# Diagonal squares in split fp32r with GpSimd's help, and another order of the first chunk's loads and weights

## Chip, cores and metric

One Trainium2 chip, one of its cores. The metric is the device time of one execution in microseconds (us); lower is better.

## What is computed

```python
B, F, E = 1024, 64, 32
x0 = jnp.transpose(x, (0, 2, 1))
# _cin_layer(x0, hidden, W, b): z[b,o,e] = sum_{f,h} W[o,f,h] * x0[b,e,f] * hidden[b,e,h] + b[o], then relu
z1 = _cin_layer(x0, x0, W1, b1, F, F)          # 128 outputs, 64 x 64 products
direct1, nxt = (z1[:, :H1, :], z1[:, H1:, :])  # 64 and 64
hidden1 = jnp.transpose(nxt, (0, 2, 1))
z2 = _cin_layer(x0, hidden1, W2, b2, F, H1)    # 64 outputs, 64 x 64 products
return jnp.sum(jnp.concatenate([direct1, z2], axis=1), axis=-1)   # over e: (1024, 128)
```

All of it is fp32. In layer 1 both factors are x, so the products of fields i and j and of j and i are the same: each is made once, with the sum of its two weights, and the 64 squares x_i * x_i go by themselves.

## The kernel before

The 32,768 columns (b, e) are cut in 32 chunks of 1,024 (`NCH`), each in two halves of 512. Fields lie on partitions. `x_fine[:, c, a]` has field row r + 2a + u on partition r + 64u (four tiles a of 1,024 columns, `NA`); a coarse tile has x, or the hidden rows h of layer 1, shifted by 8 rows per step.

Layer 1 has 4 groups q in a chunk (`L1G`), layer 2 has 8 groups g (`L2G`). A group is a product of the four fine tiles with one coarse tile, and four matmul tiles of it:

- ScalarE copies the coarse tile to PSUM (`copy1` L654, `copy2` L667). VectorE multiplies (`group1` L430, `group2` L448). In every second group of layer 2 the fourth tile is made by GpSimd (`help2`, L382).
- Layer 2 (`group2` L597) is fp32 on TensorE, the two halves of a chunk side by side on 64 output columns each; the profile shows two records for each fp32 matmul.
- Layer 1 from group 6 on (`WHOLE`) is split in fp32r: ScalarE rounds each product tile (`round_high`, "high", L675), GpSimd takes the rest (`rest`, "low", L368), and TensorE adds high by w_hi, high by w_lo (L568) and low by w_hi (L576). Groups 0 to 5 are whole fp32 (`whole1`, L553).
- The squares of a chunk: ScalarE squares 64 rows for each half (`square`, L643), and TensorE multiplies them by the diagonal weights in fp32 (`squares1`, L535): the halves lie on partitions 0 to 63 and 64 to 127, two matmuls, four records. They open the chunk's sum in PSUM.

TensorE's order is by hand. In iteration k (0 to 66) come, for even k, the squares of chunk k/2, then layer 1's groups 2k and 2k+1, then four groups of layer 2 that lag ten behind (`burst2`), so a chunk is two iterations. Every other engine has its own list by hand. Semaphores tie them: the next product of layer 1 overwrites `pairs1` when TensorE is through with the low tiles two groups back (`tiles1_used`); `round_high` of tile t waits until TensorE has used high tile t-6 (`highs_used`); TensorE's L576 waits for `lo_made` of GpSimd, and its last tile of a helped group for `helped_made`. GpSimd's list in one iteration is: two low tiles, a help, six low tiles, a help.

At the start SyncE's queue loads x and the weights in the order of L296 to L311. Group 0's coarse tile is loaded, group 1's is made by TensorE with a shift matrix from the fine rows (`shift_rows`, L525). VectorE adds the two weights of each pair (`sum_weights`, L406, L409) and makes w_lo (`split_weights`, L415). GpSimd does nothing of this.

After the chunk's last low tile ScalarE reads z1: `read_direct` into `relus` (L697), which VectorE sums, and `read_hidden` into `h_base` (L686), from which layer 2 is fed.

```python
def burst2(k):
    return [g for g in range(4 * k - LAG, 4 * k - LAG + 4) if 0 <= g < NG]
```

Of the kernel before, what the change touches and what calls it, by code (L numbers as in the profile page):

```python
# [34 lines left out]
GRP = 8  # L35

# [49 lines left out]
def copies(s):  # L86

    return s + 1 if s < 1 else s
# [15 lines left out]
def cin_program(nc, xT, w1t, w2t, small, y):  # L104
# [7 lines left out]
    with ctx:  # L112
# [16 lines left out]
        squares = sb("squares", [P, HALF])  # L129
        w1_hi = sb("w1_hi", [P, L1G * NA, O1], fp32r)  # L130
        w1_lo = sb("w1_lo", [P, L1G * NA, O1], fp32r)
        w2 = sb("w2", [P, L2G * NA, H2])
        small_sb = sb("small_sb", [P, O1 + 2])
# [7 lines left out]
        stage = pairs2[:, 0].rearrange("p a n -> p (a n)").rearrange("p (q k t o) -> p q k t o", q=L1G, k=2, o=O1)  # L141
# [11 lines left out]
        shift16 = y_sb[0:F, 0:P]  # L153

        first_fine = [sem(f"first_fine{a}") for a in range(NA)]
        fine_ready = [sem(f"fine_ready{k}") for k in range(FINE)]
# [3 lines left out]
        w1_loaded = [sem(f"w1_loaded{q}") for q in range(L1G)]  # L160
        w2_loaded = sem("w2_loaded")
        small_loaded = sem("small_loaded")
        w1_summed = sem("w1_summed")
        w1_hi_made = sem("w1_hi_made")
        w1_lo_made = sem("w1_lo_made")
        copied = sem("copied")
        first_pairs = sem("first_pairs")
        pairs_made = sem("pairs_made")
# [10 lines left out]
        squares_used = sem("squares_used")  # L179
        hidden_made = sem("hidden_made")  # L180
# [48 lines left out]
        def _(sp):  # L229
            def load_fine(c, a, n):  # L230
# [57 lines left out]
            def load_first(a):  # L288
                for u in range(2):
                    sp.dma_start(x_fine[F * u:F * u + F, 0, a],  # L290
                                 x_rows(xT, 2 * a + u, 0)).then_inc(first_fine[a], 16)

            def load_w1(q):
                sp.dma_start(stage[:, q], w1t[:, q]).then_inc(w1_loaded[q], 16)

            load_coarse(0)  # L296
            load_first(0)
            load_w1(0)
            load_first(1)
            load_first(2)  # L300
            load_first(3)
            load_w1(1)
            load_w1(2)
            load_coarse(2)
            load_w1(3)
# [516 lines left out]
```

## Time and profile before

| | |
|---|---|
| median of 3 runs | 1668.3 us (1667.84 to 1669.17) |
| the profiled execution, its own time | 1667.54 us |
| its span, first to last instruction | 1665.7 us |
| granted TensorE clock, mean | 0.999 |
| busy, share of the span | PE 99%, DVE 95%, POOL 88%, ACT 62% |

PE is TensorE's matmuls, PEld its weight loads, DVE VectorE, ACT ScalarE, POOL GpSimd, SP SyncE. The busy share of PE counts overlapping matmuls as one stretch and their ends are modelled; whether TensorE waits is read from the starts of its rows and from the idle time before them. "idle before <-X" is the idle time of an engine just before an instruction and what ended it.

### The profile page before, as it was taken

To read this page: it belongs to the slowest core of one execution; us is meant where nothing else is said; L and a number is where in the kernel's file an instruction comes from. 1 tells how busy PE (TensorE), PEld (TensorE's weight loads), DVE (VectorE), ACT (ScalarE), POOL (GpSimd) and SP (SyncE) were. 2 spreads that over 40 slices of the span, in tenths; PEclk is the share of its full clock that TensorE was granted. 3 is DMA by queue.
4 is the path that set the end of the run, shared out by engine and by line. 5 is a ranking of instruction groups with operands and counts; after the bars stand their busy time and mean duration, and the time that the engine had idled before them with its cause. 6 is when DMAs were issued, how large, how long until landed. Compare 5 with 4: busy or idle time off the path is not lost.

```text
span 1665.7 us, 19523 instructions
## 1 busy us (share of the span) xinstructions
PE 1649.1 (99%) x7260; PEld 864.4 (52%) x7260; DVE 1574.2 (95%) x469; ACT 1031.0 (62%) x1104; POOL 1466.3 (88%) x631
## 2 busy tenths in 40 slices
PE   7999999999999999999999999999999999999998
PEld 3455545545555455455455554554555545545552
DVE  6999999999999999999999999999999999999977
ACT  2576666666665666656666656666566666566642
POOL 0599999999999999999999999999999999999974
PEclk9999999999999999999999999999999999999999
DMA  9776656776567675676765676656767656766433
GB/s 229 179 187 167 146 142 165 165 164 146 138 146 185 147 165 141 144 170 158 167 143 136 157 178 151 162 136 145 178 150 168 143 139 163 171 157 154 113 81 74
DMA packets 77663, 256.17 MB, mean 154 GB/s; under 512 B 14464, under 2 KB 15616, under 8 KB 77440
## 3 DMA queue, kind: packets, MB, share of 16 engines
q1 hardware_dynamic: 77424, 254.86, 64.4%
q8 instruction: 57, 0.93, 0.3%
q14 instruction: 38, 0.31, 0.1%
q10 hardware_dynamic: 144, 0.07, 0.0%
HBM read 136.91 MB, written 0.52 MB: 83 GB/s over the span
## 4 chain that ended last, share of the span: by engine, by line
PE 97%; POOL 1%; DVE 1%; ACT 0%; DMA 0%; issue 0%; SPq 0%
PE z L597 53%; PE z L568 27%; PE z L576 13%; PE z L535 2%; PE z L553 2%; POOL low L368 1%; DMA x_fine<-xT 0%; DVE pairs L430 0%; PE coarse_ps L525 0%; DVE pairs L448 0%; POOL pairs L382 0%; ACT h_base L686 0%; DVE pairs L435 0%; SPq L251 0%; ACT high L675 0%
## 5 line engine op out<-in xcount | busy, mean ns | idle before, releaser
L368 POOL TENSOR_TENSOR low<-pairs,high 128x1024 fp32r<-128x1024 f32 x488 | 1154.5, 2398 | 169.2 <-ACT high L675 168.1
L448 DVE TENSOR_TENSOR pairs<-x_fine,coarse_ps 128x3072 f32<-128x3072 f32 (+1 forms) x256 | 977.6, 3860 | 9.8 <-PE z L597 8.4
L597 PE MATMUL z<-pairs,w 128*64 128x512 f32 x4096 | 892.8, 594 | 0.7 <-POOL pairs L382 0.7
L675 ACT ACTIVATE high<-pairs 128x1024 fp32r<-128x1024 f32 x488 | 503.3, 1050 | 324.9 <-DVE pairs L430 214.5
L430 DVE TENSOR_TENSOR pairs<-x_fine,coarse_ps 128x4096 f32<-128x4096 f32 x124 | 547.8, 4419 | 54.7 <-PE z L576 53.6
L597 PEld LDWEIGHTS z<-pairs,w 128*64 128x64 f32 x4096 | 288.6, 137 | 572.0 <-issue 561.4
L568 PE MATMUL z<-high,w_hi 128*128 128x512 f32 x976 | 386.8, 396 | 1.3 <-ACT high L675 1.3
L568 PE MATMUL z<-high,w_lo 128*128 128x512 f32 x976 | 380.5, 390 | 0.0
L382 POOL TENSOR_TENSOR pairs<-x_fine,h_coarse 128x1024 f32<-128x1024 f32 x125 | 299.5, 2396 | 7.0 <-PE z L597 7.0
L667 ACT ACTIVATE coarse_ps<-h_coarse 128x1024 f32<-128x1024 f32 x217 | 220.5, 1016 | 87.6 <-DVE pairs L448 48.1
L576 PE MATMUL z<-low,w_hi 128*128 128x512 f32 x976 | 241.3, 389 | 0.8 <-POOL low L368 0.8
L568 PEld LDWEIGHTS z<-high,w_hi 128*128 128x128 f32 x976 | 183.1, 188 | 85.9 <-issue 46.4
L654 ACT ACTIVATE coarse_ps<-x_coarse 128x1024 f32<-128x1024 f32 x127 | 129.6, 1021 | 131.7 <-DVE pairs L448 111.5
L576 PEld LDWEIGHTS z<-low,w_hi 128*128 128x128 f32 x976 | 183.1, 188 | 39.2 <-POOL low L368 1.2
L568 PEld LDWEIGHTS z<-high,w_lo 128*128 128x128 f32 x976 | 183.3, 188 | 36.5
L686 ACT ACTIVATE h_base<-z,small_sb 64x1024 f32<-64x1024 f32 x64 | 71.0, 1110 | 1.6
L706 ACT ACTIVATE relus<-z,small_sb 128x512 f32<-128x512 f32 x32 | 22.0, 687 | 54.8 <-PE z L597 54.8
L697 ACT ACTIVATE relus<-z,small_sb 64x512 f32<-64x512 f32 x64 | 43.1, 674 | 3.3 <-PE z L553 2.9
L553 PE MATMUL z<-pairs 128*128 128x512 f32 x96 | 43.5, 614 | 0.2 <-DVE pairs L409 0.2
L643 ACT ACTIVATE squares<-x_fine 64x512 f32<-64x512 f32 x64 | 39.8, 621 | 2.6 <-DMA x_fine<-xT 1.8
L535 PE MATMUL z<-squares,small_sb 64*128 64x512 f32 x128 | 38.6, 655 | 0.0
L667 ACT ACTIVATE coarse_ps<-h_base 128x1024 f32<-128x1024 f32 x32 | 32.3, 1009 | 1.8 <-DVE pairs L448 1.7
(28 smaller groups left out, 138.6 us busy)
## 6 DMA issues: line engine op xcount, KB each, us to landing
h_coarse<-h_base SPq DMA_DIRECT2D x434, 256.0 KB, 4.4
x_coarse<-xT SPq DMA_DIRECT2D x254, 256.0 KB, 5.5
x_fine<-xT SPq DMA_DIRECT2D x128, 256.0 KB, 7.6
x_fine<-xT SPq DMA_DIRECT2D x64, 512.0 KB, 6.7
pairs<-h_base SPq DMA_DIRECT2D x14, 256.0 KB, 5.0
pairs<-w1t SPq DMA_DIRECT2D x4, 512.0 KB, 10.0
w<-w2t SPq DMA_DIRECT2D x1, 1024.0 KB, 7.1
y<-y_sb SPq DMA_DIRECT2D x8, 64.0 KB
```

What stands on the lines that cost most here:

```text
L368: nc.gpsimd.tensor_tensor(low1[:, q % PAIRS1, a], pairs1[:, q % PAIRS1, a], high1[:, t % HIGHS].bitcast(fp32), ALU.subtract).then_inc(lo_m ...
L382: nc.gpsimd.tensor_tensor(products2(g)[:, NA - 1], x_fine[:, (g // L2G) % FINE, NA - 1], coarse, ALU.mult).then_inc(helped_made, 1)
L430: nc.vector.tensor_tensor(products1(q), x_fine[:, c % FINE], spread(s), ALU.mult).then_inc(pairs_made, 1)
L448: nc.vector.tensor_tensor(products2(g)[:, 0:n], x_fine[:, c % FINE, 0:n], spread(s, n), ALU.mult).then_inc(pairs_made, 1)
L535: mm = nc.tensor.matmul(z1_of(c)[:, h, :], diag[F * h:F * h + F, :], squares[F * h:F * h + F, :], start=True, stop=False)
L553: mm = nc.tensor.matmul(z1_of(c)[:, h, :], stage[:, k, 0, a], products1(q)[:, a, h * HALF:(h + 1) * HALF], start=False, stop=(k == L1G - 1 ...
L568: mm = nc.tensor.matmul(z1[:, h, :], w[:, k * NA + a, :], high1[:, t % HIGHS, h * HALF:(h + 1) * HALF], start=False, stop=False)
L576: mm = nc.tensor.matmul(z1[:, h, :], w1_hi[:, k * NA + a, :], low1[:, q % PAIRS1, a, h * HALF:(h + 1) * HALF], start=False, stop=(k == L1G ...
L597: mm = nc.tensor.matmul(z2[F * h:F * h + F, c % 2], w2[:, NA * b + a, :], products2(g)[:, a, h * HALF:(h + 1) * HALF], start=(b == 0 and a ...
L654: nc.scalar.activation(coarse_ps[:, s % 2], x_coarse[:, q % XC], ACT.Copy).then_inc(copied, 1)
L667: nc.scalar.activation(coarse_ps[:, s % 2], source, ACT.Copy).then_inc(copied, 1)
L675: nc.scalar.activation(high1[:, t % HIGHS], pairs1[:, q % PAIRS1, a], ACT.Copy).then_inc(hi_made, 1)
```

## The change

Squares from chunk 2 on (`FIRST_SQ`): only the squares of rows 0 to 31 go by themselves. For each half ScalarE makes four tiles of 32 rows by 512 columns: the whole square into `relus` (rows 0 to 31), and three fp32r ones into `squares` (rows 0 to 95). GpSimd takes the rest, whole less rounded, into rows 0 to 31 of `squares`. TensorE then needs one fp32r matmul over 96 rows for a half (weights hi, lo, hi). The first half's matmul stands at the start of the even iteration, the second's at the start of the odd one. The squares of rows 32 to 63 are written by ScalarE (`upper_square`, 32 x 1024) over rows 32 to 63 of tile 0 of the chunk's fourth group, where the same products stood twice; their weights are now in that place.

`relus`, now also the buffer of the whole squares, gets waits for `squares_lo_made` (and, for chunk 0, for the squares' matmuls of chunk 1) before `read_direct` and `read_z2`.

Start: groups 0 and 1 both have their coarse tile shifted by TensorE, and group 0's is no longer loaded. Weights come by tile, two groups to a load, between the fine rows. Tiles of groups 0 and 1 alternate on TensorE. GpSimd makes two shift matrices, adds the weights of groups 2 and 3, makes all w_lo, and makes the fourth tile of groups 3, 4 and 5. `help2(1)` stands ahead of GpSimd's first low tile. ScalarE rounds the diagonal weights (`split_diag`) behind `copy2(0)`, and VectorE takes their rest ahead of `group2(0)`.

```diff
@@ TensorE
             def squares1(c):
...
+                pe.wait_ge(squares_made, squares_count(c, 1))
+                for h in range(2):
+                    mm = nc.tensor.matmul(z1_of(c)[:, h, :], diag[SQ * h:SQ * h + SQ, :],
+                                          whole_squares[SQ * h:SQ * h + SQ, :], start=True, stop=False)
+                    mm.then_inc(squares_used, 1)
+
+            def split_squares1(c, h):
+                if h == 0:
                     pe.wait_ge(direct_made, c)
                     pe.wait_ge(hidden_made, 2 * c)
...
+                pe.wait_ge(squares_lo_made, 2 * (c - FIRST_SQ) + h + 1)
+                nc.tensor.matmul(z1[:, h, :], diag_r[0:3 * SQ, :], squares[0:3 * SQ, :],
+                                 start=(h == 0), stop=False).then_inc(squares_used, 1)
...
-            shift_rows()
+            pe.wait_ge(first_rows, 16)
+            for q in range(2):
+                shift_rows(q)
...
-                    if k % 2 == 0:
+                    if k >= 2 * FIRST_SQ:
+                        split_squares1(k // 2, k % 2)
+                    elif k % 2 == 0:
                         squares1(k // 2)
...
+                    if k == 0:
+
+                        for a in range(NA):
+                            whole1(0, a)
+                            whole1(1, a)
@@ GpSimd
+            for a in range(NA):
+                sum_weights(a)
+            help1(3)
+            split_weights(0)
+            split_weights(1)
+            help1(4)
+            split_weights(2)
+            split_weights(3)
+            help1(5)
+
+            def square_rests(k):
+
+                n = k - 2 * FIRST_SQ
+                if n < 0 or 2 * k >= NQ:
+                    return
+                pool.wait_ge(squares_made, 2 * FIRST_SQ + n + 1)
+                nc.gpsimd.tensor_tensor(squares[0:SQ, :], whole_squares[0:SQ, :],
+                                        squares[0:SQ, :].bitcast(fp32),
+                                        ALU.subtract).then_inc(squares_lo_made, 1)
...
+            help2(1)
             for k in range(FIRST_K - 1, LAST_K + 2):
+                square_rests(k)
                 for a in range(NA + 1):
-                    if a == 2:
+                    if a == 2 and k >= FIRST_K:
                         for g in part2(k - 1, 3):
                             help2(g)
@@ ScalarE
+            def split_square(k):
...
+                act.wait_ge(squares_used, squares_count(c, h) - 1)
+                x = x_fine[0:SQ, c % FINE, 0, h * HALF:(h + 1) * HALF]
+                nc.scalar.activation(whole_squares[0:SQ, :], x, ACT.Square)
+                for r in range(3):
+                    sq = nc.scalar.activation(squares[SQ * r:SQ * r + SQ, :], x, ACT.Square)
+                sq.then_inc(squares_made, 1)
+
+            def upper_square(q):
+
+                act.wait_ge(pairs_made, seq1(q) + 1)
+                nc.scalar.activation(products1(q)[SQ:F, 0], x_fine[SQ:F, (q // L1G) % FINE, 0],
+                                     ACT.Square).then_inc(upper_squares_made, 1)
...
             def round_high(q, a):
                 t = (q - WHOLE) * NA + a
                 act.wait_ge(pairs_made, seq1(q) + 1)
+                if q % L1G == L1G - 1 and a == 0:
+                    act.wait_ge(upper_squares_made, q // L1G + 1)
...
             def read_direct(c):
...
+                if c == 0:
+                    act.wait_ge(squares_used, 2 * FIRST_SQ)
+                elif c < NCH - 1:
+                    act.wait_ge(squares_lo_made, 2 * (c + 1 - FIRST_SQ) + 1)
@@ SyncE
-            load_coarse(0)
-            load_first(0)
-            load_w1(0)
...
+            for a in range(NA):
+                load_first(a)
+                load_w1(0, a)
             load_coarse(2)
-            load_w1(3)
+            for a in range(NA):
+                load_w1(1, a)
             load_coarse(3)
             load_fine(1, 0, 2)
+            load_coarse(4)
             load_fine(1, 2, 2)
-            load_coarse(4)
```

Three places of the order, with the lines of each kernel. First TensorE at the start of iteration 4 (chunk 2), before: the last groups of layer 2, the squares, and layer 1's group 8.

```order
L597 MATMUL z<-pairs,w 64x512 x32
L535 MATMUL z<-squares,small_sb 128x512 x2
L568 MATMUL z<-high,w_hi 128x512
L568 MATMUL z<-high,w_lo 128x512
L568 MATMUL z<-high,w_hi 128x512
L568 MATMUL z<-high,w_lo 128x512
```

And the same place of the change.

```order
L683 MATMUL z<-pairs,w 64x512 x32
L615 MATMUL z<-squares,diag_r 128x512
L653 MATMUL z<-high,w_hi 128x512
L653 MATMUL z<-high,w_lo 128x512
L653 MATMUL z<-high,w_hi 128x512
L653 MATMUL z<-high,w_lo 128x512
```

Two fp32 matmuls became one fp32r matmul; another stands at the start of iteration 5, where there was none.

Second GpSimd from its shift matrices (y_sb) into iteration 4, before.

```order
L361 AFFINE_SELECT y_sb<-y_sb 64x128 x3
L368 TENSOR_TENSOR low<-pairs,high 128x1024 x2
L382 TENSOR_TENSOR pairs<-x_fine,h_coarse 128x1024
L368 TENSOR_TENSOR low<-pairs,high 128x1024 x6
L382 TENSOR_TENSOR pairs<-x_fine,h_coarse 128x1024
L368 TENSOR_TENSOR low<-pairs,high 128x1024 x2
```

And of the change.

```order
L404 TENSOR_TENSOR pairs<-pairs 128x2x128 x4
L421 TENSOR_TENSOR pairs<-x_fine,x_coarse 128x1024
L410 TENSOR_TENSOR w_lo<-pairs,w_hi 128x512 x2
L421 TENSOR_TENSOR pairs<-x_fine,x_coarse 128x1024
L410 TENSOR_TENSOR w_lo<-pairs,w_hi 128x512 x2
L421 TENSOR_TENSOR pairs<-x_fine,x_coarse 128x1024
L461 TENSOR_TENSOR pairs<-x_fine,h_coarse 128x1024
L447 TENSOR_TENSOR low<-pairs,high 128x1024 x8
L461 TENSOR_TENSOR pairs<-x_fine,h_coarse 128x1024
L440 TENSOR_TENSOR squares<-relus,squares 32x512
L447 TENSOR_TENSOR low<-pairs,high 128x1024 x2
```

The help stands ahead of the first eight low tiles instead of among them, and each iteration opens with the squares' rest.

Third ScalarE in iteration 4 behind `read_hidden` (L686, now L821), to the start of iteration 5, before.

```order
L675 ACTIVATE high<-pairs 128x1024
L667 ACTIVATE coarse_ps<-h_base 128x1024
L675 ACTIVATE high<-pairs 128x1024
L654 ACTIVATE coarse_ps<-x_coarse 128x1024
L675 ACTIVATE high<-pairs 128x1024
L654 ACTIVATE coarse_ps<-x_coarse 128x1024
```

And of the change.

```order
L810 ACTIVATE high<-pairs 128x1024
L800 ACTIVATE coarse_ps<-h_base 128x1024
L810 ACTIVATE high<-pairs 128x1024
L787 ACTIVATE coarse_ps<-x_coarse 128x1024
L760 ACTIVATE relus<-x_fine 32x512
L762 ACTIVATE squares<-x_fine 32x512 x3
L810 ACTIVATE high<-pairs 128x1024
L787 ACTIVATE coarse_ps<-x_coarse 128x1024
```

Four short squares stand ahead of the iteration's eighth high tile and of the copy behind it.

## Rows read from the trace of the kernel before

**Rows 1.** The page: the chain that ended last, by engine.
```profile
PE 97%; POOL 1%; DVE 1%; ACT 0%; DMA 0%; issue 0%; SPq 0%
```
**Rows 2.** Waits, whole span: engine line <- releaser: us in total, times, longest.
```profile
POOL low L368 <- ACT high L675: 168.1, 64, 55.2
...
DVE pairs L430 <- PE z L576: 53.6, 84, 1.4
```
**Rows 3.** Timeline of PE, 800 to 860 us: start, us, what, count [idle before].
```profile
808.58 1.13 PE L535 MATMUL z<-squares,small_sb 64*128 64x512 f32 x4
809.64 0.50 PE L568 MATMUL z<-high,w_hi 128*128 128x512 f32 x1
809.98 0.40 PE L568 MATMUL z<-high,w_lo 128*128 128x512 f32 x1
...
818.84 1.98 PE L576 MATMUL z<-low,w_hi 128*128 128x512 f32 x8
820.74 13.95 PE L597 MATMUL z<-pairs,w 128*64 128x512 f32 x64
834.63 0.50 PE L568 MATMUL z<-high,w_hi 128*128 128x512 f32 x1
```
**Rows 4.** Timeline of POOL, same stretch.
```profile
821.07 4.73 POOL L368 TENSOR_TENSOR low<-pairs,high 128x1024 fp32r<-128x1024 f32 x2 [1.84 <-ACT high L675]
...
828.09 14.18 POOL L368 TENSOR_TENSOR low<-pairs,high 128x1024 fp32r<-128x1024 f32 x6
```
**Rows 5.** Timeline of DVE, same stretch.
```profile
820.92 4.42 DVE L430 TENSOR_TENSOR pairs<-x_fine,coarse_ps 128x4096 f32<-128x4096 f32 x1 [1.02 <-PE z L576]
```
**Rows 6.** Timeline of ACT, same stretch.
```profile
810.96 1.06 ACT L675 ACTIVATE high<-pairs 128x1024 fp32r<-128x1024 f32 x1 [1.97 <-PE z L568]
811.92 1.01 ACT L654 ACTIVATE coarse_ps<-x_coarse 128x1024 f32<-128x1024 f32 x1
...
848.35 1.27 ACT L643 ACTIVATE squares<-x_fine 64x512 f32<-64x512 f32 x2
```
**Rows 7.** The page: groups of instructions, here weight loads (busy, mean ns).
```profile
L568 PEld LDWEIGHTS z<-high,w_hi 128*128 128x128 f32 x976 | 183.1, 188 | 85.9 <-issue 46.4
```
**Rows 8.** Timeline of PE, 0 to 96 us.
```profile
8.27 2.89 PE L525 MATMUL coarse_ps<-x_fine,y_sb 64*128 64x512 f32 x3 [8.27 <-DMA x_fine<-xT]
...
13.93 29.45 PE L553 MATMUL z<-pairs 128*128 128x512 f32 x64 [0.21 <-DVE pairs L409]
43.32 1.13 PE L535 MATMUL z<-squares,small_sb 64*128 64x512 f32 x4
...
79.34 0.73 PE L576 MATMUL z<-low,w_hi 128*128 128x512 f32 x2 [0.82 <-POOL low L368]
```
**Rows 9.** Timeline of ACT, start.
```profile
5.29 1.03 ACT L654 ACTIVATE coarse_ps<-x_coarse 128x1024 f32<-128x1024 f32 x1 [2.86 <-DMA x_coarse<-xT]
...
43.43 1.37 ACT L697 ACTIVATE relus<-z,small_sb 64x512 f32<-64x512 f32 x2 [2.89 <-PE z L553]
...
66.25 1.06 ACT L675 ACTIVATE high<-pairs 128x1024 fp32r<-128x1024 f32 x1 [3.54 <-DVE pairs L430]
```
**Rows 10.** Timeline of DVE, start.
```profile
27.95 0.29 DVE L406 TENSOR_TENSOR pairs<-pairs 64x128 f32<-64x128 f32 x1
...
48.16 4.42 DVE L448 TENSOR_TENSOR pairs<-x_fine,coarse_ps 128x4096 f32<-128x4096 f32 x1 [0.85 <-ACT coarse_ps L667]
...
78.13 8.75 DVE L430 TENSOR_TENSOR pairs<-x_fine,coarse_ps 128x4096 f32<-128x4096 f32 x2
```
**Rows 11.** Timeline of POOL, 0 to 96 us.
```profile
1.76 1.14 POOL L361 TENSOR_SCALAR_AFFINE_SELECT y_sb<-y_sb 64x128 f32<-64x128 f32 x3
58.09 4.72 POOL L368 TENSOR_TENSOR low<-pairs,high 128x1024 fp32r<-128x1024 f32 x2 [55.19 <-ACT high L675]
...
83.72 4.74 POOL L368 TENSOR_TENSOR low<-pairs,high 128x1024 fp32r<-128x1024 f32 x2 [2.09 <-ACT high L675]
```
**Rows 12.** Busy time of each engine in a window; last column DMA, GB/s.
```profile
28.00:32.00 4.00, 4.00 (x10) 1.71 (x9) 3.97 (x3) 0.63 (x1) 0.00 (x0) 1.00 1.05 228
```

More of the change, by code:

```diff
@@ L128, in cin_program @@
         pairs2 = sb("pairs2", [P, PAIRS2, NA, CH])
-        squares = sb("squares", [P, HALF])
+        squares = sb("squares", [P, HALF], fp32r)
         w1_hi = sb("w1_hi", [P, L1G * NA, O1], fp32r)
@@ L132, in cin_program @@
         w2 = sb("w2", [P, L2G * NA, H2])
+        with nc.sbuf_tensor("diag_r", [P, O1], fp32r) as diag_r:
+            pass
         small_sb = sb("small_sb", [P, O1 + 2])
@@ L150, in cin_program @@
         z_out = z2[:, (GRP - 1) % 2, 0:2 * P].rearrange("p (k o) -> p k o", k=2)
-        shift16 = y_sb[0:F, 0:P]
+        shifts = [y_sb[0:F, P * k:P * k + P] for k in range(2)]
+        whole_squares = relus
+        first_rows = sem("first_rows")
         first_fine = [sem(f"first_fine{a}") for a in range(NA)]
+        second_fine = sem("second_fine")
         fine_ready = [sem(f"fine_ready{k}") for k in range(FINE)]
@@ L159, in cin_program @@
         last_ready = [sem(f"last_ready{b}") for b in range(1, L2G)]
-        w1_loaded = [sem(f"w1_loaded{q}") for q in range(L1G)]
+        w1_loaded = [sem(f"w1_loaded{r}{a}") for r in range(2) for a in range(NA)]
         w2_loaded = sem("w2_loaded")
@@ new lines, in sum_weights, with split_weights @@
+            def sum_weights(a):
+                pool.wait_ge(w1_loaded[NA + a], 16)
+                nc.gpsimd.tensor_tensor(stage[:, 1, a, :, 0], stage[:, 1, a, :, 0], stage[:, 1, a, :, 1],
+                                        ALU.add).then_inc(w1_late_summed, 1)
+            def split_weights(q):
+                pool.wait_ge(w1_hi_made, q + 1)
+                k = q * NA
+                nc.gpsimd.tensor_tensor(w1_lo[:, k:k + NA], weights(q, 0), w1_hi[:, k:k + NA].bitcast(fp32),
+                                        ALU.subtract).then_inc(w1_lo_made, 1)
@@ L724, in _ @@
             round_w1(3)
+            upper_square(3)
             act.wait_ge(small_loaded, 16)
+            square(1)
             copy1(4)
-            square(1)
             copy1(5)
@@ L738, in _ @@
             copy2(2)
+            upper_square(7)
             round_high(7, 0)
@@ L756, in _ @@
                     round_high(u, 1)
-                if k % 2 == 0 and u < NQ:
-                    square(k // 2)
                 if u < NQ:
@@ L770, in _ @@
                     read_z2((k - 5) // 2)
+                if k % 2 == 1 and u < NQ:
+                    upper_square(v)
                 if u < NQ:
@@ L805 @@
     xt = x.transpose(1, 0, 2).reshape(F, N)
[L806 to L807 removed]
+    w1f, w1r = (np.array(W1[:, i, j].transpose(1, 2, 0).reshape(P, L1G, NA, O1)) for i, j in ((f1, c1), (c1, f1)))
+    upper_rows = np.arange(SQ, F)
+    w1f[SQ:F, L1G - 1, 0] = W1[:, upper_rows, upper_rows].transpose(1, 0)
+    w1r[SQ:F, L1G - 1, 0] = 0
+    diag = np.tile(W1[:, rows[:SQ], rows[:SQ]].transpose(1, 0), (P // SQ, 1))
     b1 = np.asarray(L0_rec_b1).reshape(O1, 1)
```

236 lines of the change are left out of this document (137 added, 99 removed).

## The prediction

> **What bounds the kernel now.** The reader begins with the page's chain: 97% of what ended last is TensorE [rows 1]. A chain alone does not show that TensorE never waits, so next come the starts of its rows in a late stretch [rows 3]. The squares' four records start at 808.58 and the next row at 809.64: they hold TensorE for 1.06 us. The first fp32r matmul behind fp32 ones takes 0.34 us to the next (809.64 to 809.98); the 39 after it, to 818.84, take 0.227 each. Layer 2's 64 records take 13.89 (820.74 to 834.63). No row there has an idle time. From 808.58 to 834.63 an even iteration is 26.05 us, an odd one the same less 1.06, so 24.99; one chunk is 51.04. From 80 us to 1660 us, TensorE's work is the time.
>
> Then the covers, for a shorter TensorE time counts only while the others keep up. The waits of the whole span [rows 2]: GpSimd idles 168.1 us for high tiles, of it 55.2 in one wait at the start; so 112.9 in the 60 iterations from 4 on and one or two before them, 1.87 each (1.84 in [rows 4]). VectorE waits 53.6 us for TensorE's low matmuls. GpSimd is thus the engine with least to give for added work, and VectorE has 0.9 us in an iteration.
>
> **The squares.** For chunks 2 to 31, 30 of them, 1.06 us goes and two fp32r matmuls come. I price each at 0.227: same columns, fewer rows; the 0.34 behind an fp32 row is paid by whatever comes first, before and after. 30 x (1.06 - 0.454) = 18.2 us less. Bounds: both matmuls cost nothing extra at best (31.8 less, excluded, since they stream 512 columns as all rows of 0.227 do); at worst each costs what an fp32 pair does now, 0.53, and the gain is nil.
>
> A rule speaks against this. The weight load of L568 is 188 ns on average [rows 7], yet the matmuls follow each other at 0.227 with a load between any two: the loads lie under the matmul ahead. I keep that for the 96-row load. The Trainium skill, "TensorE: Matmul & The Clock Gate", part 3 on packing small matmuls, says that a weight load overlaps running matmuls only when its row group differs; by it, the two half-height squares before could hide theirs and the 96-row ones could not. The sum by it would be 60 x 0.188 = 11.3 us worse; the trace disagrees for 128-row loads.
>
> **GpSimd.** Each iteration from 4 to 63 gets one subtraction of 32 x 512. A low tile of 128 x 1024 follows the last at 2.36 us (14.18 for six [rows 4]). No row has 512 columns. Half of 2.36 is 1.18 if all of it goes by columns; the full 2.36 is the other end, if the length decided nothing. The nearest short row, three selects of 64 x 128 in 1.14 [rows 11], gives 0.38 each; 128 columns at the tile's pace would be 0.29, so 0.09 stays fixed. I take 1.18 + 0.09 = 1.27. 60 x 1.27 = 76, and the iterations are shorter by 18 in sum: 94 of the 112.9 us of idle time. GpSimd stays just ahead: 0.3 us in an iteration. It becomes the bound at (112.9 - 18.2) / 60 = 1.58 us, and the kernel is slower than now from 1.88 on.
>
> **ScalarE.** Behind the copy of group 2k+2 stand four squares of 512 columns. Two take 1.27 now [rows 6], so 2.6. With T the start of an iteration on TensorE: the seventh high tile waits for high matmul 2k,0 and starts 1.32 after layer 1's first row (809.64 to 810.96), so T + 1.54. Steps of 0.96 [rows 6] bring the copy, then 2.6 the squares: the eighth high tile starts at T + 6.1 and GpSimd's low tile of it at T + 7.2. TensorE wants that low tile at T + 10.8 (0.34 + 40 - 1 + 3 steps of 0.227, and the square's). The tile takes 2.4: ready at T + 9.6. Cover 1.2 us, and GpSimd idles a little here instead of at its first tile. `upper_square` (1.0, ahead of a high tile that GpSimd takes 5 us later) and the copy behind the squares (VectorE multiplies by it from T + 11.5) lie under other work: nothing. VectorE's list is the same length; of its 53.6 us of waiting 18 go. Second product of an iteration: gated by the last low matmul (818.84 + 1.9 to 820.92 [rows 5]), as before.
>
> **The start, to the end of chunk 0.** Before, TensorE begins at 8.27 when the third and fourth loads are in, and its first records are 0.85 apart (three in 2.89 [rows 8], the low of the two clock levels, 1.2 GHz); the fast pace, 0.429, holds from 17.5 on, 9.2 us after the first matmul. 64 records at 0.429 are 27.5; 13.93 to 43.32 is 29.4, so 1.9 goes to the slow pace. The changed kernel needs only the first load: ScalarE had the first two by 5.29 [rows 9], so about 4.5. Two shifts are eight records, 6.9 us, to 11.4; chunk 0's squares 1.7, to 13.2. If the fast pace comes again 9.2 us after the first matmul, at 13.7, then 0.5 is lost: chunk 0 ends at 13.2 + 0.5 + 27.5 = 41.2. **2.1 us less.** Bounds: 0.7 if the pace comes no earlier than before, 2.8 if the squares hide. VectorE needs 2.9 us for a pair of tiles and a sum of weights, TensorE 3.4 for the pair: no gap. Loads: 3 MB by the last pair at 228 to 250 GB/s [rows 12] are in by 16 us, wanted at 18. Everything of group 4 is in 7 us ahead of its use, as GpSimd's and ScalarE's work for groups 3 to 5 is.
>
> **From there to iteration 3's end**, in us after that end of chunk 0, C (43.32 before, 41.2 now). `read_direct` started at once (43.43 [rows 9]); now `relus` holds chunk 1's squares until TensorE has used them: + 1.04. VectorE's `group2(0)` (48.16 [rows 10]) also waits for ScalarE's first rounding of the diagonal, 0.3, and its own subtraction (0.29 for 64 x 128 [rows 10]): + 0.5. So VectorE, and with it GpSimd's first low tile (C + 14.77 [rows 11]), come 1.5 later. Eight low tiles follow without the help between them (2.36 less; its input is loaded right behind the hidden rows, while GpSimd still idles). But `upper_square(7)` stands ahead of high tile 7,0, whose product comes 1.5 later too: it was ready at C + 24.0 (66.25 + 1.06 [rows 9]), now at 24.0 + 1.5 + 1.0 = 26.5, where GpSimd wants it at 14.77 + 1.54 + 9.4 = 25.7: + 0.9 with its signal. Sum 1.54 - 2.36 + 0.9 = 0.1: TensorE ends iteration 3's low tiles at C + 36.8 (80.07 before [rows 8], C + 36.75). The gain from moving the help is eaten. **Nothing.**
>
> **Iteration 4.** VectorE's group 8 (78.13 [rows 10], C + 34.8) now starts at C + 36.4, since VectorE is without a gap there. So GpSimd's low tile 8,0 starts at C + 41.95 (83.72 before [rows 11], C + 40.4). Nine jobs later, 21.2 us, low 9,3 is ready: C + 63.15. TensorE is there at C + 36.8 + 13.9 + 10.8 = 61.5; before it was there at 62.4 for a tile ready at 61.6. **1.7 us more**, the place of one new wait. After it GpSimd has caught up by 0.8 us and no later iteration waits. Bounds 0 and 3.
>
> **The tail** (layer 2 alone, sums, turn, store) is unchanged: nothing.
>
> **Sum.** - 18.2 - 2.1 + 0 + 1.7 = - 18.6. The profiled execution took 1667.54 (span 1665.7, the rest around it 1.8), 0.8 under the median of 1668.3. It becomes 1649.0, the span 1647.1, and the median **1649.7 us**.
>
> **Rivals.**
> *GpSimd becomes the bound, and the kernel is slower.* Place: the subtraction at the head of GpSimd's list in each iteration. Price: if it takes the full 2.36 us, an iteration is 23.66 + 2.36 = 26.0 us against 25.5 on average now; 60 x 0.5 = 30, less 0.4 from the start: 1698 us. It decides against the change from 1.88 us on. For it: no row has a short two-input operation there. Against: the select of 0.38 us [rows 11], so that little of a tile's 2.36 can be fixed. Chance 7%.
> *GpSimd is the bound by little* (1.58 to 1.88 us, or its other waits do not close up): a gain between 18 and nothing; for 1.73 an iteration of 25.39 against 25.5, 60 x 0.13 and the start's 0.4: 1660. Chance 11%.
> *The weight load is not hidden*: each 96-row load of up to 188 ns stands between layer 2's last matmul and the square, which wait for each other; 11.3 us back: 1661. Chance 5%. It is the rule named above.
> *The change does not do what it says at the start*: TensorE's early matmuls do not bring the fast pace earlier, or a load is late; 1.4 to 4 us back, 1651 to 1654. It lies in the range and in the forecast's sign. Chance 12%.
> *ScalarE or VectorE becomes the bound*: four more squares push the copies that VectorE waits for; VectorE's 0.9 us less 0.3 in an iteration is 0.6 of cover. If 0.6 to 0.9 more is lost there, 60 x 0.3: near 1667. Chance 3%.
>
> **Chances and range.** Forecast 62%, with 12% for the start on its side. A measurement of this kernel can tell 0.2%, 3.3 us. Faster by over that: 62 + 12 + 5 and 9 of the 11: 0.88. Within: 0.04. Slower: 0.08, the first rival and a little for what I do not see. Range: below, no wait in iteration 4 and the best start, 1649.7 - 2.4, and somewhat for rows that pack better: 1645. Above it takes in a late start, the load that is not hidden and half of the near bound: 1661.
>
> **What will show it.** TensorE: two rows of about 0.23 to 0.34 with 96 rows in a chunk, and 50.4 us for a chunk instead of 51.04. GpSimd: the 32 x 512 row's mean; under 1.58 and idle time of some 20 us in sum for high tiles. One wait of TensorE for a low tile in iterations 3 and 4 each. First shift near 4.5, chunk 0's end near 41.2. Wrong if TensorE waits for L447's low tiles in every iteration (GpSimd or ScalarE), if the chunk stays at 51, or if the subtraction takes over 1.6 us.

## The result and the profile after

The changed kernel takes 1653.4 us (median of 4 runs, 1651.8 to 1654.0) against 1668.1 for the kernel before on the same chip: ratio 0.9914, 95% interval 0.9902 to 0.9926. It is faster by 14.7 us, inside the range, 3.7 above the forecast of 1649.7. The profiled execution spans 1652.0 us; the sum had said 1647.1. What follows asks where these 4.9 us went.

The timeline of PE in a late stretch of the changed kernel answers to [rows 3].

```profile
804.17 0.50 PE L615 MATMUL z<-squares,diag_r 96*128 96x512 f32 x1
804.51 0.40 PE L653 MATMUL z<-high,w_hi 128*128 128x512 f32 x1
804.75 0.40 PE L653 MATMUL z<-high,w_lo 128*128 128x512 f32 x1
...
808.17 1.98 PE L662 MATMUL z<-low,w_hi 128*128 128x512 f32 x8
...
813.61 1.97 PE L662 MATMUL z<-low,w_hi 128*128 128x512 f32 x8
815.51 13.95 PE L683 MATMUL z<-pairs,w 128*64 128x512 f32 x64
829.40 0.50 PE L615 MATMUL z<-squares,diag_r 96*128 96x512 f32 x1
```

One record of 96 rows stands where four of 64 rows stood, and there is still no idle time. From 804.17 to 829.40 an iteration is 25.23 us, and a chunk 50.46 (51.04 before). The 96-row matmul pays the 0.34 us behind the fp32 rows, and the first high matmul behind it 0.24, not 0.34. Layer 2's 64 records take 13.89 us up to the 96-row one (815.51 to 829.40), as long as they took up to the fp32 squares.

Three groups of instructions: busy us, mean ns of one, idle us before them. The first is the load of the 96-row weights, the other two are GpSimd's.

```profile
L615 PEld LDWEIGHTS z<-squares,diag_r 96*128 96x128 f32 x60 | 11.2, 186 | 48.7 <-issue 48.7
L440 POOL TENSOR_TENSOR squares<-relus,squares 32x512 fp32r<-32x512 f32 x60 | 76.3, 1272 | 0.0
L447 POOL TENSOR_TENSOR low<-pairs,high 128x1024 fp32r<-128x1024 f32 x488 | 1156.3, 2391 | 32.8 <-ACT high L810 32.8
```

The subtraction takes 1.272 us (forecast 1.27), 76 us in all; from its start to the next job's it is 1.24. GpSimd's idle time for high tiles went from 168.1 [rows 2], of which 55.2 was one wait at the start, to 32.8 us, and 5.4 of that lie in iteration 3. The rest is 0.46 an iteration (1.87 before), where the forecast had 0.3. It is spent at one place, shown by GpSimd's timeline, the same stretch as [rows 4]:

```profile
811.25 2.42 POOL L447 TENSOR_TENSOR low<-pairs,high 128x1024 fp32r<-128x1024 f32 x1 [0.45 <-ACT high L810]
813.61 2.41 POOL L461 TENSOR_TENSOR pairs<-x_fine,h_coarse 128x1024 f32<-128x1024 f32 x1
815.95 1.27 POOL L440 TENSOR_TENSOR squares<-relus,squares 32x512 fp32r<-32x512 f32 x1
817.19 4.71 POOL L447 TENSOR_TENSOR low<-pairs,high 128x1024 fp32r<-128x1024 f32 x2
```

And ScalarE's, which answers to [rows 6]:

```profile
807.65 0.62 ACT L760 ACTIVATE relus<-x_fine 32x512 f32<-32x512 f32 x1
808.18 1.90 ACT L762 ACTIVATE squares<-x_fine 32x512 fp32r<-32x512 f32 x3
810.11 1.06 ACT L810 ACTIVATE high<-pairs 128x1024 fp32r<-128x1024 f32 x1
```

With T = 804.17 the eighth high tile starts at T + 5.9 and its low tile at T + 7.1; the prediction had 6.1 and 7.2. The reader sees what four short squares cost: they take GpSimd's idle time from its first tile and put it here, and TensorE feels nothing.

The start is where it went otherwise. Timeline of PE, which answers to [rows 8]:

```profile
4.35 7.19 PE L595 MATMUL coarse_ps<-x_fine,y_sb 64*128 64x512 f32 x8 [4.35 <-DMA x_fine<-xT]
11.47 2.08 PE L603 MATMUL z<-relus,small_sb 32*128 32x512 f32 x4
13.47 30.01 PE L638 MATMUL z<-pairs 128*128 128x512 f32 x64
43.41 1.13 PE L603 MATMUL z<-relus,small_sb 32*128 32x512 f32 x4
...
77.65 0.73 PE L662 MATMUL z<-low,w_hi 128*128 128x512 f32 x2 [1.07 <-POOL low L447]
79.98 1.22 PE L662 MATMUL z<-low,w_hi 128*128 128x512 f32 x2 [1.60 <-POOL low L447]
81.14 16.52 PE L683 MATMUL z<-pairs,w 128*64 128x512 f32 x64
```

TensorE starts 3.9 us sooner, as said (4.35 against 8.27), and chunk 0 ends at C = 43.41, not sooner at all: the records stay 0.85 us apart until 18.1. And behind the waits of iteration 3 there are 16.52 us for 64 records that take 13.95 elsewhere: two records with 0.73 before take 1.22 at 79.98, and the granted clock of the trace is 0.5 from 79.5 to 86.4. TensorE had fallen back to the lower of its two levels (1.2 of 2.4 GHz). With it the wait in iteration 4 that the sum held did not show: TensorE came late by more than the tile did.

Before any further run, then, I held three theories. One: the squares' part is right, and the start lost 3.7 us up to iteration 4's start (97.6 against 93.9). Two: the rise of the clock hangs on what TensorE does before it, not on when it starts. Three: the fall hangs on the waits in iteration 3. Against the first stood a rival: that the squares' new waits, not the new start, cost these us.

### The profile page after: what moved, and what is told of

The parts are those of the page before. It is cut to its first block, busy times and chain, and to the rows that moved or that the text cites. A ratio compares the mean times of both kernels' runs of the same rounds, so it can differ in the third digit from the quotient of the medians.

```text
span 1652.0 us, 19906 instructions
## 1 busy us (share of the span) xinstructions
PE 1639.0 (99%) x7204; PEld 868.8 (53%) x7204; DVE 1565.0 (95%) x464; ACT 1173.0 (71%) x1318; POOL 1555.8 (94%) x706
## 4 chain that ended last, share of the span: by engine, by line
PE 97%; DVE 1%; ACT 1%; POOL 1%; issue 0%; DMA 0%; ACTq 0%
PE z L683 54%; PE z L653 26%; PE z L662 13%; PE z L638 2%; PE z L615 2%; DVE pairs L501 1%; POOL low L447 1%; PE coarse_ps L595 0%; ACT high L810 0%; DMA x_fine<-xT 0%; PE z L603 0%; ACT h_base L821 0%; DVE pairs L520 0%; ACT pairs L768 0%; ACT coarse_ps L787 0%
## 5 line engine op out<-in xcount | busy, mean ns | idle before, releaser
L447 POOL TENSOR_TENSOR low<-pairs,high 128x1024 fp32r<-128x1024 f32 x488 | 1156.3, 2391 | 32.8 <-ACT high L810 32.8
L501 DVE TENSOR_TENSOR pairs<-x_fine,coarse_ps 128x4096 f32<-128x4096 f32 (+1 forms) x124 | 545.7, 4402 | 44.2 <-PE z L662 40.7
L653 PE MATMUL z<-high,w_hi 128*128 128x512 f32 x976 | 380.5, 390 | 0.0
L762 ACT ACTIVATE squares<-x_fine 32x512 fp32r<-32x512 f32 x180 | 112.7, 626 | 1.4
L440 POOL TENSOR_TENSOR squares<-relus,squares 32x512 fp32r<-32x512 f32 x60 | 76.3, 1272 | 0.0
L821 ACT ACTIVATE h_base<-z,small_sb 64x1024 f32<-64x1024 f32 x64 | 71.2, 1112 | 1.6
L837 ACT ACTIVATE relus<-z,small_sb 64x512 f32<-64x512 f32 x64 | 43.3, 676 | 6.1 <-PE z L603 5.7
L768 ACT ACTIVATE pairs<-x_fine 32x1024 f32<-32x1024 f32 x32 | 33.9, 1059 | 6.6 <-DVE pairs L501 5.9
```

The costliest lines, as they stand in the source:

```text
L447: nc.gpsimd.tensor_tensor(low1[:, q % PAIRS1, a], pairs1[:, q % PAIRS1, a], high1[:, t % HIGHS].bitcast(fp32), ALU.subtract).then_inc(lo_m ...
L501: nc.vector.tensor_tensor(products1(q)[:, 0:n], x_fine[:, c % FINE, 0:n], spread(s, n), ALU.mult).then_inc(pairs_made, 1)
L653: mm = nc.tensor.matmul(z1[:, h, :], w[:, k * NA + a, :], high1[:, t % HIGHS, h * HALF:(h + 1) * HALF], start=(q >= L1G * FIRST_SQ and k = ...
L762: sq = nc.scalar.activation(squares[SQ * r:SQ * r + SQ, :], x, ACT.Square)
```

## The experiments

The table has for each profile the start of TensorE's first matmul, the end of its slow pace, the end of chunk 0 (C), the start of iteration 5 (T5), their difference, how long the granted clock fell behind iteration 3's waits, and the span, all in us of the profiled execution. `again` and `fill_again` are the changed kernel and `fill` a second time.

| run | first | fast from | C | T5 | T5 - C | fall | span |
|---|---|---|---|---|---|---|---|
| before | 8.3 | 17.4 | 43.3 | 119.9 | 76.6 | - | 1665.7 |
| changed | 4.4 | 18.1 | 43.4 | 122.8 | 79.4 | 6.8 | 1652.0 |
| again | 4.5 | 19.0 | 43.9 | 122.3 | 78.4 | 3.4 | 1651.6 |
| fill | 4.3 | 16.0 | 42.4 | 120.8 | 78.4 | - | 1650.0 |
| shift128 | 5.8 | 10.5 | 40.4 | 118.8 | 78.4 | - | 1648.0 |
| squares_only | 8.1 | 19.3 | 44.2 | 122.7 | 78.6 | - | 1651.9 |
| start_only | 4.4 | 18.8 | 43.8 | 120.2 | 76.4 | - | 1666.0 |
| chain | 4.5 | 17.5 | 43.2 | 119.8 | 76.6 | 3.4 | 1649.0 |
| best | 5.6 | 11.4 | 40.8 | 117.0 | 76.3 | 3.4 | 1646.3 |
| best_fill | 5.6 | 11.3 | 40.7 | 117.1 | 76.4 | - | 1646.3 |
| fill_again | 4.6 | 17.9 | 43.4 | 121.8 | 78.4 | - | 1651.0 |
| pool512 | 4.3 | 16.5 | 42.6 | 121.0 | 78.4 | - | 1681.7 |
| pool_second | 4.4 | 18.2 | 43.5 | 121.9 | 78.4 | 3.4 | 1654.0 |

Behind T5 all runs with the split squares take the same 1529.2 us, the two with more work for GpSimd (pool512 and pool_second) aside. C differs by up to 1.5 us between profiles with the same start (42.4 to 43.9), so a difference in C of that size can't be put down to an edit.

### The two parts apart

**squares_only** has the change's squares on the start of before (this diff and those below are against the changed kernel):

```diff
-            for a in range(NA):
-                load_first(a)
-                load_w1(0, a)
...
+            load_coarse(0)
+            load_first(0)
+            load_w1(0)
...
-            help2(1)
```

> The squares of the change on the start of before (loads, sums, shift and help where they were). The 60 iterations give back 17.4 us in either case. Theory of two parts that add: the waits on relus and on the diagonal's rest (1.5 us) and upper_square ahead of high tile 7,0 (0.9) lengthen the chain to iteration 3's last low tile; iteration 4 begins 1.5 to 2.4 us later than before's 93.9, and another 2.6 later if TensorE's longer waits bring the slow clock: span 1650 to 1653.3. Rival: all 3.7 us lost at the start come from the new order of the start; then iteration 4 begins at 93.9 and the span is 1648.3.

1653.9 us, ratio 0.9921 (0.9904 to 0.9937), span 1651.9. Timeline of PE:

```profile
44.16 1.13 PE L556 MATMUL z<-relus,small_sb 32*128 32x512 f32 x4
...
67.84 1.08 PE L632 MATMUL z<-pairs,w 128*64 128x512 f32 x4 [1.57 <-POOL pairs L405]
...
81.99 0.73 PE L611 MATMUL z<-low,w_hi 128*128 128x512 f32 x2 [1.59 <-POOL low L391]
82.65 13.95 PE L632 MATMUL z<-pairs,w 128*64 128x512 f32 x64
```

Iteration 4 begins at 96.5, 2.6 us later than before's 93.9 (1.5 to 2.4 were expected): 0.8 by C, which came with a late rise of the clock, and 1.8 between C and there. No fall came, although TensorE waits 1.57 + 0.55 + 1.59 us.

**start_only** keeps the new start and squares every chunk in fp32:

```diff
-FIRST_SQ = 2
+FIRST_SQ = N // CH
...
-        whole_squares = relus
+        whole_squares = squares
```

> The new start with the squares in whole fp32 for every chunk, in a buffer of their own, so without the waits on relus and without the diagonal's rounding; upper_square stays. Iterations stay at 51.04 us for a chunk. Theory: the start alone gives the moved help (2.4 us) less upper_square's 0.9 and chunk 0's end 0.1 later: iteration 4 begins at 92.5, span 1664.3, and no slow clock. Rival: the new start is what lost 3.7 us; then 97.6, and a span of 1669.4.

1667.7 us, ratio 1.0005 (0.9996 to 1.0014), span 1666.0: nothing gained and nothing lost. It is neither what I expected (1664.3) nor the rival (1669.4). Timeline of PE:

```profile
43.77 1.13 PE L603 MATMUL z<-squares,small_sb 32*128 32x512 f32 x4
...
78.56 0.73 PE L662 MATMUL z<-low,w_hi 128*128 128x512 f32 x2 [1.59 <-POOL low L447]
79.22 10.52 PE L683 MATMUL z<-pairs,w 128*64 128x512 f32 x48
90.58 3.65 PE L683 MATMUL z<-pairs,w 128*64 128x512 f32 x16 [0.83 <-DVE pairs L520]
```

The low tiles end at C + 35.5, 1.3 earlier than before (C + 36.75); the moved help less upper_square would give 1.5. But then TensorE waits 0.83 us for VectorE's product of group 5: VectorE's list, without a gap from group 7 on, is the next in line, and iteration 4 begins at C + 50.4 against C + 50.6.

From C to T5, before took 76.6. squares_only adds 1.9 to it, start_only takes 0.2 away, and both together give 78.4, which is what the changed kernel takes when its clock does not fall far (again, fill, shift128). The parts add. So the rival to my first theory holds: the new waits of the squares cost 1.9 us there, and the new start is worth 0.2 against C and nothing at C.

**chain** takes two of the new waits away: chunk 1's whole squares get the memory of the split squares, which nothing uses before chunk 2, and VectorE takes the diagonal's rest later, not ahead of `group2(0)`.

```diff
+        with nc.sbuf_tensor("early_squares", [P, HALF], fp32) as early_squares:
+            pass
...
+        def squares_of(c):
+            return early_squares if c == 1 else whole_squares
...
                 if c == 0:
-                    act.wait_ge(squares_used, 2 * FIRST_SQ)
+                    act.wait_ge(squares_used, 2)
...
             reduce1(0)
+            dve.wait_ge(diag_hi_made, 1)
+            nc.vector.tensor_tensor(diag_r[SQ:2 * SQ, :], diag[SQ:2 * SQ, :], y_sb[SQ:2 * SQ, 0:O1],
+                                    ALU.subtract).then_inc(diag_lo_made, 1)
             group2(1)
```

> Chunk 1's whole squares get a place of their own (the memory of the split squares, free until chunk 2), so read_direct of chunk 0 no longer waits for them, and the diagonal's rest is taken by VectorE two products later. Theory: these two waits are 1.5 us of the chain from chunk 0's end C to iteration 3's last low tile. Then VectorE's first product of layer 2 starts at C + 4.9 instead of C + 6.6, iteration 3's last low tile is multiplied 1.5 us earlier against C, and iteration 4 begins at C + 50.7 instead of the C + 52.2 of fill and shift128: span 1.5 us under that of the changed kernel at the same C and clock, 1648.5 to 1650. Rival: the chain is held by something else there (ScalarE's own list, TensorE's group 1); then iteration 4 begins at C + 52.2 as before.

1650.7 us, ratio 0.9902 (0.9887 to 0.9917), span 1649.0. T5 - C fell from 78.4 to 76.6, 1.8 where 1.5 was expected; what each of the two waits costs alone was not tried. One of the two waits of TensorE for low tiles is gone, the other is as long as it was:

```profile
74.42 1.95 PE L667 MATMUL z<-low,w_hi 128*128 128x512 f32 x6
77.95 0.73 PE L667 MATMUL z<-low,w_hi 128*128 128x512 f32 x2 [1.59 <-POOL low L452]
78.62 15.65 PE L688 MATMUL z<-pairs,w 128*64 128x512 f32 x64
```

### The clock's rise

**shift128** lets the two shifts run over all 128 rows, the lower 64 of each shift matrix being zero:

```diff
-        shifts = [y_sb[0:F, P * k:P * k + P] for k in range(2)]
+        shifts = [y_sb[:, P * k:P * k + P] for k in range(2)]
...
-                                          x_fine[0:F, 0, 0, h * HALF:(h + 1) * HALF], start=True, stop=True)
+                                          x_fine[:, 0, 0, h * HALF:(h + 1) * HALF], start=True, stop=True)
...
             pe.wait_ge(first_rows, 16)
+            pe.wait_ge(first_fine[0], 16)
```

> The two shifts run over all 128 rows (the shift matrices' lower half is zero), so they also wait for the second load, 0.6 us. Theory: the fast pace follows matmuls over 128 rows (3.5 us after the first of them in the kernel before, 4.6 in the changed one) and shifts over 64 rows do not bring it. Then it comes at 9 to 10 us instead of 18.1, chunk 0 ends at 39 to 40.5 instead of 43.4, and the span is 1648 to 1649.5. Rival: the pace comes at 17 to 18 us whatever the rows; then chunk 0 ends at 43.4 to 44 and the span is 1652.0 to 1652.6.

1649.9 us, ratio 0.9896 (0.9881 to 0.9911), span 1648.0. Timeline of PE:

```profile
5.75 6.02 PE L596 MATMUL coarse_ps<-x_fine,y_sb 128*128 128x512 f32 x8 [5.75 <-DMA x_fine<-xT]
11.70 1.13 PE L604 MATMUL z<-relus,small_sb 32*128 32x512 f32 x4
12.76 27.73 PE L639 MATMUL z<-pairs 128*128 128x512 f32 x64
40.42 1.13 PE L604 MATMUL z<-relus,small_sb 32*128 32x512 f32 x4
```

Although it starts 1.4 us later than in the changed kernel, the fast pace is there from 10.5 on (9 to 10 was expected): the last shifts are quicker (eight in 6.0 us instead of 7.2), the squares take 1.1 instead of 2.1, and chunk 0's 64 records take 27.7 instead of 30.0. C is 3.0 us earlier than in the changed kernel, and 2.0 to 3.5 earlier than in the eight profiles with its start. `best` and `best_fill`, with the same shifts, have the rise at 11.4 and 11.3. In the other ten profiles of the table it came between 16.0 and 19.3, whether the shifts over 64 rows began at 4.3 or at 8.3, and 9.2 to 13.7 us behind the first of them. So the prediction's rule for this term (9.2 us after the first matmul) was wrong; by these rows the rise followed the first matmuls over 128 rows by 2.6 to 5.5 us in those ten profiles (they start at 13.4 to 13.9 there) and by 4.7 to 5.9 in the three, and 9 us of matmuls over 64 and 32 rows, as in the changed kernel from 4.35 to 13.47, did not bring it. The reason within the chip was not tried.

### The waits of iteration 3 and the clock's fall

**fill** puts matmuls without use into the two waits:

```diff
                     t = (q - WHOLE) * NA + a
+                    if q == 7:
+                        for _ in range((0, 0, 4, 6)[a]):
+                            nc.tensor.matmul(z2[:, 1, :], w1_hi[:, 0, :],
+                                             w1_hi[:, 0:NA].rearrange("p a o -> p (a o)"),
+                                             start=True, stop=True)
                     pe.wait_ge(lo_made, t + 1)
```

> Ten fp32r matmuls of 0.23 us without use, into a PSUM bank that is free there, stand in TensorE's two waits of iteration 3 (four ahead of low tile 7,2, six ahead of 7,3). Theory: those waits brought the slow clock of layer 2's burst behind them. Then the burst takes 13.9 us instead of 16.5, iteration 4 begins at about 95.0 us instead of 97.6, and the wait that I had forecast for low tile 9,3 in iteration 4 shows, 1.0 to 1.7 us: the span is 1650.4 to 1651. Rival: the clock falls there for another reason; then the burst stays at 16.5 and the span at 1652.0.

1653.1 us, ratio 0.9916 (0.9901 to 0.9931), span 1650.0. Timeline of PE:

```profile
75.38 1.07 PE L662 MATMUL z<-w_hi 128*128 128x512 f32 x4
76.60 0.73 PE L667 MATMUL z<-low,w_hi 128*128 128x512 f32 x2
77.17 1.53 PE L662 MATMUL z<-w_hi 128*128 128x512 f32 x6
78.96 0.73 PE L667 MATMUL z<-low,w_hi 128*128 128x512 f32 x2 [0.25 <-POOL low L447]
79.62 10.52 PE L688 MATMUL z<-pairs,w 128*64 128x512 f32 x48
90.97 3.65 PE L688 MATMUL z<-pairs,w 128*64 128x512 f32 x16 [0.83 <-DVE pairs L520]
...
103.72 0.50 PE L653 MATMUL z<-high,w_hi 128*128 128x512 f32 x1 [0.47 <-ACT high L815]
```

The burst has its full pace, and the wait that I had forecast and not found comes out, in two pieces: inside the burst for VectorE's group 5 (0.83 us idle; by the starts of rows the burst takes 14.93 instead of 13.89), and 0.97 in iteration 4 (26.20 instead of 25.23), most of it for high tile 9,3, which stands behind ScalarE's four squares. Together 2.0 by the starts, against 1.7 in the sum. But the place was not the one I named: GpSimd's low tile 9,3 holds the last low matmuls by 0.2 us only (2.19 for the eight instead of 1.98). And shift128, with the same two waits as the changed kernel (1.06 and 1.60) and nothing in them, did not fall either. So I ran both again.

> The changed kernel unaltered, to see how often the clock falls behind iteration 3's waits: in its first four runs two had a mean granted clock of 0.997 (1652.0 and 1652.2 us of span), two 0.999 (1650.0 and 1651.2). Theory: with TensorE idle for 2.7 us in all between 75 and 81 us the fall comes in some runs and not in others; about half of these show 0.997 or 0.998, spans 1650 to 1652.3. Rival: the fall depends on the placement of the program or the chip; then all or none show it.

> The kernel of run fill again. Theory: with the waits filled the clock never falls: all runs 0.999 or 1.0, spans 1650 to 1651.3, so that its median lies 0.5 to 1 us under that of the changed kernel. Rival: the fall has nothing to do with these waits; then about as many runs at 0.997 as without the filling.

**again**: 1652.7 us, ratio 0.9914 (0.9900 to 0.9927), with a fall in its profile, half as long as the first:

```profile
78.16 0.73 PE L662 MATMUL z<-low,w_hi 128*128 128x512 f32 x2 [1.04 <-POOL low L447]
80.48 1.22 PE L662 MATMUL z<-low,w_hi 128*128 128x512 f32 x2 [1.59 <-POOL low L447]
81.63 15.02 PE L683 MATMUL z<-pairs,w 128*64 128x512 f32 x64
```

**fill_again**: 1653.0 us, ratio 0.9914 (0.9901 to 0.9928), no fall in its profile. The two medians do not differ, and the half to one us that I expected is not there. The reader finds why in the table: T5 - C is 78.4 with a fall of 3.4 us (again, pool_second) as without one (fill, fill_again, shift128, pool512), since TensorE then waits for VectorE's and ScalarE's tiles that much less; only the long fall of the first profile (6.8 us) cost 1.0. Of the profiles whose waits of about 1.6 us were left empty, five had a fall (changed, again, chain, best, pool_second) and four had none (shift128, pool512, squares_only, start_only); the three that were filled (fill, fill_again, best_fill) had none. The executions without a profile cannot be counted by their mean granted clock, for again's profile has a fall at a mean of 0.999. That the waits cause the fall is thus suggested and not settled: three filled profiles are few where four unfilled ones had no fall either. What decides in which execution it comes stays open. The traces show one regularity that no run was made to test: the fall began 61.4 us after the rise in four of the five profiles, and 64.9 after it in best. Its cost is known, 0 to 1 us.

### GpSimd's margin

**pool512** adds a second short instruction to each iteration, **pool_second** to every second one:

```diff
+                same = whole_squares[0:SQ, HALF - 512:HALF]
+                nc.gpsimd.tensor_tensor(same, same, ident[0:SQ, P - 1:P].to_broadcast([SQ, 512]),
+                                        ALU.add).then_inc(spare_made, 1)
```

> A second short GpSimd instruction in each iteration from 4 on (it adds zero to the whole squares after they were used). Theory: GpSimd has 0.3 to 0.5 us to give in an iteration and is the bound behind that: 23.66 + 2 x 1.24 = 26.1 us for an iteration instead of 25.23, 60 of them, the span is 1652 + 55 = 1705 to 1710. Rival: GpSimd is not near the bound (its waits for high tiles are slack that opens elsewhere); then the span stays under 1660.

> The same instruction in every second iteration only. Theory: two iterations take 2 x 23.66 + 3 x 1.24 = 51.0 us instead of 50.46, which gives back nearly all that the squares gained: span 1652 + 30 x 0.58 = 1668 to 1670. Rival: the mean cost of 0.62 us in an iteration still lies under waits: 1652 to 1655.

pool512: 1683.5 us (one run, span 1681.7). Timeline of POOL, then the waits of the span:

```profile
804.73 1.27 POOL L441 TENSOR_TENSOR squares<-relus,squares 32x512 fp32r<-32x512 f32 x1
805.96 1.03 POOL L445 TENSOR_TENSOR relus<-relus,ident 32x512 f32<-32x512 f32 x1
806.96 4.70 POOL L451 TENSOR_TENSOR low<-pairs,high 128x1024 fp32r<-128x1024 f32 x2
```
```profile
PE z L666 <- POOL low L451: 17.0, 55, 1.6
```

GpSimd is the bound now: TensorE waits for it in 55 iterations and an iteration is 25.77 us. The direction was as expected, the size was not (1705 to 1710): the added instruction, one of whose inputs is a single column repeated, took 1.00 us from start to start and not 1.24, and GpSimd's ten long jobs are 23.53 us, not 23.66; 23.53 + 1.24 + 1.00 = 25.77. pool_second: 1655.8 us (one run, span 1654.0), not the 1668 to 1670 of the theory, and close to the rival's 1652 to 1655: two iterations need 2 x 23.53 + 2 x 1.24 + 1.00 = 50.54 against 50.46, 30 x 0.08 = 2.4 us, and behind T5 it takes 1532.1 us, 2.9 more than the 1529.2 of the other runs. So the changed kernel has 25.23 - 23.53 - 1.24 = 0.46 us to give in an iteration, the idle time seen above, and the subtraction would have become the bound at 1.70 us. The prediction said 1.58.

### Together

**best** is shift128 and chain, and one copy moved up:

```diff
+            copy1(7)
             for a in range(1, NA):
                 round_high(6, a)
-            copy1(7)
```

> shift128 and chain together, and the copy of group 7 ahead of the high tiles 6,1 to 6,3 on ScalarE, for which VectorE idled 1.0 us. If the three parts add: C at 40.4, VectorE and the low tiles of group 7 2.5 us earlier against C than in the changed kernel, iteration 4 at about 90.1 and span 1645.5. If the copy only moves the wait to high tile 6,1: 1646.5. The wait of 1.8 us in iterations 3 and 4 for VectorE's products and the ninth tile's high stays in either case.

**best_fill** fills its one wait in iteration 3 with seven matmuls.

> The kernel of run best with seven matmuls without use in the one wait that it has left in iteration 3 (1.6 us, low tile 7,3). Theory: spans of 1645.2 to 1645.5 as in best's runs without the fall, never 1646.3 or more. Rival: no difference from best, 1645.2 to 1647.0.

best: 1647.7 us, ratio 0.9884 (0.9868 to 0.9901). best_fill: 1646.9 us, ratio 0.9880 (0.9866 to 0.9893). Both spans are 1646.3 in the profile and 1644.7 to 1647.0 in the other runs: the filling makes no difference that can be told. best_fill's 1646.3 came without a fall, against the expectation of 1645.2 to 1645.5. shift128 and chain add (3.0 and 1.8 us); the copy took VectorE's 1.02 us of idle time away and gave only 0.3 in T5 - C, so the span is near the rival's 1646.5 and not the 1645.5 of three parts that add. Both beat the changed kernel by 5 to 6 us. Timeline of PE, best_fill:

```profile
5.60 6.48 PE L601 MATMUL coarse_ps<-x_fine,y_sb 128*128 128x512 f32 x8 [5.60 <-DMA x_fine<-xT]
...
40.74 1.13 PE L609 MATMUL z<-early_squares,small_sb 32*128 32x512 f32 x4
...
74.28 0.73 PE L673 MATMUL z<-low,w_hi 128*128 128x512 f32 x2 [1.27 <-POOL low L453]
```

The last line is a wait for low tile 7,2 that best's profile has not: the copy that was moved up waits for its load, 1.4 us in best and 2.5 in best_fill, and the high tiles 6,1 to 6,3 stand behind it.

## Why the prediction was right, and where it was off

- **What bounds the kernel, and the squares.** Right. The chunk went from 51.04 to 50.46 us, 0.58 less where 0.606 was said: 17.4 us for 30 chunks, 0.8 less than the 18.2 of the sum.
- **The rule on weight loads.** The 96-row load takes 186 ns and lies under the matmul ahead, as that of 128 rows: layer 2's 64 records take 13.89 us up to the 96-row record and took 13.89 up to the squares before, and from it to the next record it is 0.34, as from any fp32r record behind fp32 ones. The Trainium skill, "TensorE: Matmul & The Clock Gate", part 3, says that a weight load overlaps running matmuls only when its row group differs. These rows show that this load does not wait, and 11 us hung on it.
- **GpSimd.** The price of 1.27 was right, and in part by luck. Half a long tile, 1.18, is sound. But the 0.09 added to it was read from three selects in 1.14 us, and a select itself takes 0.285 in that trace: the 0.09 is the gap between selects that wait for each other. The subtraction measures 1.24 from start to start and 1.272 as its own length. The room for it was taken from GpSimd's idle time; from the starts of its jobs, which pool512 and pool_second bear out, the bound lies at 1.70, not 1.58. The rival, GpSimd as the bound and slower, is a real mechanism (pool512 shows it) 0.46 us away.
- **ScalarE.** Right within 0.2 us, and with it the place of GpSimd's new idle time.
- **The start, to the end of chunk 0.** The step that failed. It took the fast pace to come 9.2 us after TensorE's first matmul, from one case. TensorE began 3.9 us sooner and C stayed at 43.4: + 2.2 us against the sum, and outside the step's own bounds (0.7 to 2.8 sooner). The fast pace came 13.7 us after the first matmul, which is about 1.9 of it; chunk 0's squares took 2.0 where 1.7 was said. shift128 shows what was missing: with shifts over 128 rows C is 3.0 us earlier than in the changed kernel.
- **From there to iteration 3's end and iteration 4.** The steps up to iteration 3's end (+ 1.5, - 2.4, + 0.9) have the right mechanism, and chain and the two separate parts bear them out (1.9 for the squares' waits, -0.2 for the start). Their sum was short: T5 - C is 78.4 without a long fall, not 77.5. The burst behind iteration 3 starts at C + 37.25 (fill) where it started at C + 36.7 before and "nothing" was forecast: 0.6, of which 0.3 is that VectorE's first product of layer 2 comes 1.8 later and not 1.5. The other 0.3 is the last step, 2.0 where + 1.7 was said. That step named the wrong wait: VectorE's group 5 and ScalarE's high tile 9,3 hold TensorE, and GpSimd's low tile 9,3 hardly does.
- **The fall of the clock** was not foreseen. In the profiled execution it cost 1.0, in others less or nothing.

2.2 + 0.9 + 1.0 + 0.8 = 4.9 us, the difference of the spans. The rival "the change does not do what it says at the start" (12%) is what came: TensorE's early matmuls did not bring the fast pace, and 2.2 us of its 1.4 to 4 were lost there. In the spans the squares give 17.4 us; 3.7 of it are lost before iteration 4 begins, which leaves the 13.7 by which the two differ. The start gave nothing.

## What to carry to other kernels

Where one engine is dense for the whole run, a change that shortens its steady iteration is worth its count times the difference, and the question is only how much idle time the helper engines have left; take it from the jobs' time from start to start, for the idle time beside a row can be less than the room there is (here 0.12 us in an iteration). A start that is moved earlier on one engine gives nothing if a clock, or a second engine's list behind it, sets the end: read at what time the pace changes in more than one run before putting a number on it. A buffer that is shared to save memory brings a wait that is paid once at the start; look whether the memory of a later buffer is free for the first use.

## What the runs showed that was not expected

- With shifts over 64 rows TensorE's fast pace came at 16.0 to 19.3 us, whether its first matmul was at 4.3 or 8.3; with shifts over 128 rows from 5.6 or 5.8 on, at 10.5 to 11.4.
- The granted clock fell to its lower level for 3.4 or 6.8 us behind waits of 1.6 us in iteration 3, in some executions of a kernel and not in others; a fall of 3.4 cost nothing where the next wait took it up.
- A GpSimd addition over 32 x 512, one input of which is a repeated column, took 1.03 us; the subtraction of two full inputs of the same size 1.27.
